# Three by-key banks in turn, and by-key and by-query score halves side by side, in an attention tower on one core

## The edit

Four edits are made together.

- By-key scores take the banks 4, 5 and 6 in turn. Since 16 matmul results a head are not a multiple of three, the loop over groups is unrolled by three, and bank numbers go by the head.
- In one step TensorE's order was: by-key (s, 1), by-key (s+1, 0), values, by-query upper, by-query lower. It is now: by-key (s, 1), by-query lower, values, by-query upper, by-key (s+1, 0). The wait for a free by-query bank stands ahead of the lower half, and each by-key matmul waits for one exponential.
- In the last group, the inverse sums of images 1 and 2 are loaded after the maxima of the second head are sent and no longer before, with a semaphore for each image. The first exponential of the gate runs one step earlier.
- GpSimd takes its two long-fulfilled waits ahead of those for the row maxima.

```diff
         def key_bank(head, s, j):
-            return S2A + (2 if j else s % 2)
+            return S2A + (NT * 2 * head + 2 * s + j) % 3
...
                     if last and u == 1:
-                        for b in range(B - 1):
-                            load_inverse(b)
+                        load_inverse(0)
...
+                    if last and u == 1:        # behind send_max_rows
+                        for b in range(1, B - 1):
+                            load_inverse(b)
...
+                pool.wait_ge(max_turned[v], g2 + 1)
+                pool.wait_ge(max_seq, k + 1)
                 pool.wait_ge(s1_reduced[0], g * (NT // 2) + NT // 2)
                 pool.wait_ge(s1_reduced[1], g * (NT // 2) + NT // 2)
-                pool.wait_ge(max_turned[v], g2 + 1)
-                pool.wait_ge(max_seq, k + 1)
...
-                        if last and (u, s) == (RING - 1, NT - 2):
+                        if last and (u, s) == (RING - 1, NT - 3):
                             act.wait_ge(gap_ready, 1)
...
-            with act.Fori(1, G // RING - 1) as it:
-                attend_act(it, False, False)
+            with act.Fori(1, G // RING - 1, 3) as it:
+                for n in range(3):
+                    attend_act(it + n, 1 + n, False, False)
...
+            def scores_lower(g, s, u):
+                pe.wait_ge(s1_reduced[s % 2], g * (NT // 2) + s // 2)
+                scores_by_query(g, s, u, 0)
+
             def scores_upper(g, s, u):
-                pe.wait_ge(s1_reduced[s % 2], g * (NT // 2) + s // 2)
-                scores_by_query(g, s, u, 1)
-
-            def scores_lower(g, s, u):
-                scores_by_query(g, s, u, 0).then_inc(s1_ready, 1)
+                scores_by_query(g, s, u, 1).then_inc(s1_ready, 1)
...
                     for s in range(NT):
-                        if s == NT - 1 and not end:
-                            pe.wait_ge(max_rows[v % 2][0], it * (2 * N_MAX_ROWS) + ((u + 1) // 2 + 1) * N_MAX_ROWS)
                         if s == 0:
                             pe.wait_ge(max_rows[u % 2][1], it * (2 * N_MAX_ROWS) + (u // 2 + 1) * N_MAX_ROWS)
-                        for j in range(2):
-                            pe.wait_ge(exp_done[j], g * NT + (s + 1))
-                        scores_by_key(s, u, 1)
-                        if s + 1 < NT:
-                            scores_by_key(s + 1, u, 0)
-                        elif not end:
-                            scores_by_key(0, v, 0)
+                        pe.wait_ge(exp_done[0], g * NT + (s + 1))
+                        scores_by_key(head, s, u, 1)
+
+                        def next_by_key():
+                            pe.wait_ge(exp_done[1], g * NT + (s + 1))
+                            if s + 1 < NT:
+                                scores_by_key(head, s + 1, u, 0)
+                            elif not end:
+                                pe.wait_ge(max_rows[v % 2][0],
+                                           it * (2 * N_MAX_ROWS) + ((u + 1) // 2 + 1) * N_MAX_ROWS)
+                                scores_by_key(head + 1, 0, v, 0)
+
+                        if ahead:
+                            scores_lower(g + 2, s, (u + 2) % RING)
+                        else:
+                            next_by_key()
                         if s == 0 and not start:
                             values(it, g - 1, NT - 2, (u - 1) % RING)
...
                         if ahead:
                             scores_upper(g + 2, s, (u + 2) % RING)
-                            scores_lower(g + 2, s, (u + 2) % RING)
+                            next_by_key()
```

More of the change, by code:

```diff
@@ L269, in vit_tower_kernel @@
         inverse_stored = [sem(f"inverse_stored{i}") for i in range(2)]
-        ao_loaded = [sem(f"ao_loaded{i}") for i in range(2)]
+        ao_loaded = [sem(f"ao_loaded{b}") for b in range(B)]
         ao_scaled = sem("ao_scaled")
@@ L311, in vit_tower_kernel, with key_bank @@
         S1A, S2A, PVB = 0, 4, 7
-        def key_bank(s, j):
-            return S2A + (2 if j else s % 2)
+        def key_bank(head, s, j):
+            return S2A + (NT * 2 * head + 2 * s + j) % 3
         Q_TERMS = (slice(0, 3), slice(3, 6, 2), slice(4, 5))
@@ L427, in load_sums @@
                                  o_scratch[NH * b:NH * (b + 1), 0:DH, HALF * j:HALF * (j + 1)]
-                                 ).then_inc(ao_loaded[b // (B - 1)], 16)
+                                 ).then_inc(ao_loaded[b], 16)
             def store_inverse(b):
@@ L656, in scale_attention @@
             def scale_attention(b):
-                pool.wait_ge(ao_loaded[b // (B - 1)], 4 * 16 * (1 if b == B - 1 else B - 1))
+                pool.wait_ge(ao_loaded[b], 4 * 16)
                 gp.tensor_tensor(ao_all[:, b, :], ao_all[:, b, :], inv_all[:, b, :], ALU.mult).then_inc(ao_scaled, 1)
@@ L790, in output_copy, with attend_act @@
                 A.activation(o_t[:, v % 2, :], ps[:, PVB, 0:2 * P], ACT.Copy).then_inc(o_copied[v], 1)
-            def attend_act(it, first, last):
+            def attend_act(it, group, first, last):
                 for u in range(RING):
@@ L800, in attend_act @@
                                 act.wait_ge(pv_done[s % 4], g * (NT // 4) + (s // 4 + 1))
-                            A.activation(probs[:, s % 4, HALF * j:HALF * (j + 1)], ps[:, key_bank(s, j), :],
+                            A.activation(probs[:, s % 4, HALF * j:HALF * (j + 1)], ps[:, key_bank(group * RING + u, s, j), :],
                                          ACT.Exp).then_inc(exp_done[j], 1)
@@ L804, in attend_act @@
                                 output_copy(it, g, u)
-                        if last and (u, s) == (RING - 1, NT - 2):
+                        if last and (u, s) == (RING - 1, NT - 3):
                             act.wait_ge(gap_ready, 1)
                             A.activation(e_gap[:, TILES[0]], gap[:, TILES[0]], ACT.Exp).then_inc(e_gap_ready, 1)
-            attend_act(0, True, False)
-            with act.Fori(1, G // RING - 1) as it:
-                attend_act(it, False, False)
-            attend_act(G // RING - 1, False, True)
+            attend_act(0, 0, True, False)
+            with act.Fori(1, G // RING - 1, 3) as it:
+                for n in range(3):
+                    attend_act(it + n, 1 + n, False, False)
+            attend_act(G // RING - 1, G // RING - 1, False, True)
             output_copy(G // RING, G, 0)
@@ L1463, in _, with scores_by_key @@
             pe.wait_ge(v_pad_ready, B)
-            def scores_by_key(s, u, j):
+            def scores_by_key(head, s, u, j):
                 corner = s == NT - 1 and j == 0
                 rows = slice(UPPER * j, UPPER * j + MAXROWS)
-                last = mm(ps[:, key_bank(s, j), :], k_ring[rows, u, P * s:P * (s + 1)],
+                last = mm(ps[:, key_bank(head, s, j), :], k_ring[rows, u, P * s:P * (s + 1)],
                           q_ring[rows, u, HALF * j:HALF * (j + 1)], start=True, stop=not corner)
@@ L1473, in scores_by_key @@
                     for i in range(PARTS):
-                        last = mm(ps[:, key_bank(s, j), 0:P], x_ring[:, u, i, :], flip_b[:, :], start=False,
+                        last = mm(ps[:, key_bank(head, s, j), 0:P], x_ring[:, u, i, :], flip_b[:, :], start=False,
                                   stop=(i == PARTS - 1))
@@ L1569, in _, with attend_pe @@
                       (3, 1): [(turn_logits, 0)], (3, 4): [(turn_norm, 1)]}
-            def attend_pe(it, first, last):
+            def attend_pe(it, group, first, last):
                 for u in range(RING):
-                    g = it * RING + u
+                    g, head = it * RING + u, group * RING + u
                     ahead = not (last and u >= RING - 2)
@@ L1582, in attend_pe @@
                         pe.wait_ge(max_rows[u][0], N_MAX_ROWS)
-                        scores_by_key(0, u, 0)
+                        scores_by_key(head, 0, u, 0)
                     for s in range(NT):
-                        if s == NT - 1 and not end:
-                            pe.wait_ge(max_rows[v % 2][0], it * (2 * N_MAX_ROWS) + ((u + 1) // 2 + 1) * N_MAX_ROWS)
                         if s == 0:
                             pe.wait_ge(max_rows[u % 2][1], it * (2 * N_MAX_ROWS) + (u // 2 + 1) * N_MAX_ROWS)
-                        for j in range(2):
-                            pe.wait_ge(exp_done[j], g * NT + (s + 1))
-                        scores_by_key(s, u, 1)
-                        if s + 1 < NT:
-                            scores_by_key(s + 1, u, 0)
-                        elif not end:
-                            scores_by_key(0, v, 0)
+                        pe.wait_ge(exp_done[0], g * NT + (s + 1))
[12 more added lines that the diff above has]
+                            next_by_key()
                         if s == 0 and not start:
@@ L1609, in attend_pe @@
                             stage(b)
[L1611 to L1614, removed]
+            attend_pe(0, 0, True, False)
```

(4 more changed lines are left out.)

## What the kernel has to compute

```python
h = tok_ref(x)        # q,k,v = x@W+b; y = ((gamma * (q k^T)) v) @ Wo + bo; PReLU
h = h + attn_ref(layernorm(h))
h = h + ffn_ref(layernorm(h))   # 8 experts, top 2 of them by softmax(top_vals)

# attn_ref: 8 heads of 8 features, so 4 x 8 = 32 heads of 1024 x 1024 scores
qkv = (x @ qkv_w + qkv_b).reshape(Bw, Nw, 3, nh, dh)
attn = jnp.einsum('bnhd,bmhd->bhnm', q * scale, k)
bias = jnp.transpose(rpb_table[rel_idx], (2, 0, 1))    # by relative position, clipped
attn = jax.nn.softmax(attn + bias[None], axis=-1)
out = jnp.einsum('bhnm,bmhd->bnhd', attn, v).reshape(Bw, Nw, Cd)
return out @ proj_w + proj_b
```

## The kernel as it stood

| what | value |
|---|---|
| time, median of 3 | 544.62 us (544.58 to 544.85) |
| the profiled execution's own time, its span | 543.22 us, 541.4 us |
| busy over the span: PE, DVE, ACT, POOL | 508.7, 448.7, 360.7, 101.1 us |
| busy from 300 to 400 us: PE, DVE, ACT | 99.88, 97.65, 91.84 us of 100 |
| one head in the steady part (`L930` at 304.86 and again at 314.44) | 9.58 us |
| mean granted TensorE clock | 0.975 |

### Profiler output for the unedited kernel

How to read it: one execution, slowest core, us unless ns; L and a number is a source line. 1 busy time by engine, 2 the same in 40 slices (tenths; PEclk the granted TensorE clock), 3 DMA queues, 4 the chain that set the end, 5 groups by cost and what they waited for, 6 DMA issues and landing times.

```text
span 541.4 us, 13018 instructions
## 1 busy us (share of the span) xinstructions
PE 508.7 (94%) x4152; PEld 170.5 (31%) x4156; DVE 448.7 (83%) x625; ACT 360.7 (67%) x643; POOL 101.1 (19%) x229
## 2 busy tenths in 40 slices
PE   7999898668999999999999999999998889999996
PEld 6233233221333333333333333333332332242221
DVE  2658687967999999999999999999999577787753
ACT  2011222456899998999999999999998576536442
POOL 9821013134010010100101011010110531211100
PEclk9999999965999999999999999999999899999999
DMA  7920269483233232332323223232243001000000
GB/s 248 269 74 2 54 209 253 128 242 118 58 92 82 69 88 77 88 82 68 88 72 90 80 73 83 72 92 79 75 135 93 22 12 44 12 19 2 19 21 19
DMA packets 53185, 47.39 MB, mean 88 GB/s; under 512 B 26298, under 2 KB 41123, under 8 KB 53155
## 3 DMA queue, kind: packets, MB, share of 16 engines
q1 hardware_dynamic: 53154, 47.00, 31.7%
HBM read 30.80 MB, written 16.70 MB: 88 GB/s over the span
## 4 chain that ended last, share of the span: by engine, by line
PE 77%; DVE 12%; issue 4%; ACT 2%; DMA 2%; POOL 1%; SPq 1%; DVEq 0%; POOLq 0%; ACTq 0%
PE ps L1485 23%; PE ps L1391 13%; PE ps L1470 11%; PE ps L1634 6%; PE ps L1660 6%; PE ps L1324 4%; PE ps L1313 4%; DVE nmax L927 4%; DVE gated L952 2%; PE ps L1474 1%; PE ps L1647 1%; DVE qk_rest L992 1%; ACT probs L801 1%; PE ps L1536 1%; PE ps L1293 1%
## 5 line engine op out<-in xcount | busy, mean ns | idle before, releaser
L801 ACT ACTIVATE probs<-ps 128x512 f32<-128x512 f32 x512 | 278.8, 598 | 36.5 <-PE ps L1470 24.3
L927 DVE TENSOR_REDUCE nmax<-ps 128x1 f32<-128x1024 f32 x210 | 241.7, 1214 | 8.2 <-PE ps L1391 7.6
L1485 PE MATMUL ps<-probs,v_ring 128*32 128x256 f32 x2048 | 165.3, 396 | 0.3 <-ACT o_t L790 0.3
L1470 PE MATMUL ps<-q_ring,k_ring 51*128 51x512 bf16 x512 | 102.4, 387 | 5.7 <-DMA q_ring<-maxima 3.7
L1391 PE MATMUL ps<-k_ring,q_ring 48*128 48x512 bf16 x480 | 95.5, 392 | 0.4
L1485 PEld LDWEIGHTS ps<-probs,v_ring 128*32 128x32 f32 x2048 | 40.7, 108 | 61.6 <-issue 32.7
L1223 DVE TENSOR_TENSOR probs<-probs,ps 128x1024 f32<-128x1024 f32 x32 | 39.0, 1220 | 20.0 <-PE ps L1647 13.6
L820 ACT ACTIVATE probs<-ps,wide_w 128x1024 f32<-128x1024 f32 x32 | 35.1, 1114 | 27.8 <-PE ps L1634 26.4
L1391 PEld LDWEIGHTS ps<-k_ring,q_ring 48*128 48x128 bf16 x480 | 23.2, 93 | 95.7 <-issue 64.4
L641 POOL TENSOR_TENSOR max_p<-nmax,zeros 128x8 bf16<-128x8 f32 x32 | 6.5, 202 | 249.3 <-DVE nmax L927 235.9
L952 DVE SCALAR_TENSOR_TENSOR gated<-ps,v_s,gamma_sb 128x1024 f32<-128x1024 f32 x32 | 40.7, 1281 | 14.1 <-PE ps L1313 13.6
(11 more groups left out here) (177 smaller groups left out, 404.3 us busy)
## 6 DMA issues: line engine op xcount, KB each, us to landing
k_ring<-qk_parts SPq DMA_DIRECT2D x64, 96.0 KB, 2.4
q_ring<-qk_parts SPq DMA_DIRECT2D x64, 96.0 KB, 2.4
gamma_sb<-gamma_t SPq DMA_DIRECT2D x4, 1024.0 KB, 10.6
v_padded<-v_pad SPq DMA_DIRECT2D x4, 1024.0 KB, 5.7
v_ring<-v_padded SPq DMA_DIRECT2D x32, 128.0 KB, 3.2
outputs<-o_t SPq DMA_DIRECT2D x32, 128.0 KB
qk_parts<-qk_h SPq DMA_DIRECT2D x8, 384.0 KB, 4.7
x_ring<-bias_parts SPq DMA_DIRECT2D x32, 96.0 KB, 3.0
```

Source lines behind the costliest of these rows:

```text
L801: A.activation(probs[:, s % 4, HALF * j:HALF * (j + 1)], ps[:, key_bank(s, j), :], ACT.Exp).then_inc(exp_done[j], 1)
L927: V.tensor_reduce(nmax[:, par, s:s + 1], scores, AX, ALU.max, negate=True).then_inc(s1_reduced[s % 2], 1)
L1470: last = mm(ps[:, key_bank(s, j), :], k_ring[rows, u, P * s:P * (s + 1)], q_ring[rows, u, HALF * j:HALF * (j + 1)], start=True, stop=not c ...
L1485: last = mm(ps[VC * j:VC * (j + 1), PVB, 0:2 * P], v_ring[:, u, m, :], probs[:, m % 4, 2 * P * j:2 * P * (j + 1)], start=(m == 0), stop=(m ...
```

## Forecast, written ahead of the run

The prediction took TensorE and VectorE, almost level at 9.58 us a steady head, as the bound. It summed 544.6 + 9 (longer heads) - 3.5 (moved loads) = 550 us and predicted 549.5 us, range 539 to 557.

## On the chip

New time over old: 1.0638, so slower.

The kernel after takes 578.18 us (577.06 to 580.74) against 544.6 us: ratio 1.0638, 95% interval 1.0609 to 1.0666, 33.6 us slower. The profiled execution took 577.06 us, its span is 575.3 us against 541.4 us, the mean granted TensorE clock 0.972 against 0.975. So the clock is not the cause. Ratios and intervals go by fast executions alone; one slow one occurred, 1080.2 us, among the ten of the kernel with only its loops unrolled.

A forecast was written before the change was run, and what follows sets the result against it.

The forecast's parts named there:

- A loss by the bank's loop: Steady heads: split by-query fill plus maximum takes 2.39 us per two steps, 0.3 us more a head, +9 us.
- corner and transpose: Steady heads: this work, formerly with slack beside the other engine, now partly adds, taking 9.6 us to 9.9 a head.
- No cheaper step: TensorE's steady step: matmul count and alternation between row halves stay, so the step stays at 1.15 us.
- Moved loads worth 3.5 us: Tail: the by-key matmul's 2.74 us wait behind maxima and the low clock after it go, some 3.5 us back.
- The strongest way to the other side: Steady heads: loop hides behind TensorE's 1.15 us step, tail gain remains, about 540 us; faster by over 0.2% given 0.30.

## Review

### Why the prediction was right in its direction and wrong in its size

**The main cause.** The kernel became 33.6 us slower, and most of it comes from TensorE's new order in a step: the lower by-query half ahead of the values, the upper half behind them. VectorE can start only when both are written, so each fill now contains the values' 0.57 us, and with two pairs of banks the loop of fill and maximum takes 2.59 us for two steps where TensorE alone needs 2.3. VectorE, which had been busy 97.6% of the steady part, then waits after every second maximum, 7.8 us in 90 us against 0.5. With this order alone put into the kernel before, a steady head took 10.67 us against some 9.63 and the kernel 568.70 us against 543.66, 25.0 us. Within the order, moving only the lower half back behind the values won 0.30 us of the 1.0 us a head, and 0.52 us where the output copy was early as well.

**A loss by the bank's loop: right in mechanism, too small.** The prediction added the loop up as 2.39 us (0.06 hand-over, 0.26 lower half, 0.57 values, 0.36 upper half to maximum, 1.14 maximum) and came to 9.6 us for eight steps, 9.9 with the corner, 0.3 us more a head and 9 us in all. Measured are 0.05 + 0.31 + 0.57 + 0.43 + 1.23 = 2.59 us. Three terms were short, by 0.05, 0.07 and 0.09 us, and two of them by their reading. The maximum was taken as the mean of five in a row, 1.14 us, but its bank comes free only when a single one, 1.23 us long, is over. The 0.36 us ran from a start in the chain of work (311.80) to a start in the timeline (312.16), and the two views do not always give a matmul the same start. The timeline of TensorE in the kernel before has the same fill at 311.73:

```profile
311.73 0.39 PE L1391 MATMUL ps<-k_ring,q_ring 48*128 48x512 bf16 x2
```

That makes 0.43 us, as in the kernel after. Four such loops make 10.36 us, and the remaining 0.29 us a head are about what had been allowed for corner and transpose, though some 0.1 us of it belongs to the late copy. Since TensorE's own 2.3 us hid all but 0.09 us of the predicted loop, an error of 0.2 us in 2.39 made the loss three times as large: 28.4 us for 28 heads.

**The late copy: left out.** ScalarE copies each head's output between two exponentials. The by-key half (s+1, 0) now comes behind the values, so the exponential ahead of the copy of the last output, and the copy, are late, and the values of step 2 wait 0.46 us for it. With the copy moved forward alone the kernel after took 571.11 us, with the lower half behind the values alone 570.63 us, with both 559.93 us; a steady head 10.50, 10.35 and 9.98 us against 10.65. The two delays lie in one loop. Of the 0.35 us that the last run still stands above 9.63, 0.27 us is that run's own order at the corner (the extra matmuls between the two by-key halves); the rest was not followed up.

**The unrolled loop: left out.** The prediction had no term for the longer loop body. At the one turn of the loop TensorE, ScalarE and VectorE stop; the intervals around it are 6.3 us longer than two steady heads. Unrolling alone, in the kernel before, took 548.43 us against 544.53, and doubled the instruction bytes that are moved (0.29 to 0.62 MB on one queue). In the kernel before, the body of one group turned five times without an interval above 9.87 us, and from 290 to 400 us the instruction queues moved nothing, against 13 packets with the loops unrolled. The Trainium skill, "Runtime: NRT & Kernel Launch", section "Instruction fetch mechanics", says that a taken branch to a target outside the current window of pages has to be fetched by DMA before execution goes on. The trace agrees as far as it goes: idle times of 2.21 and 3.65 us on ScalarE and TensorE with no semaphore behind them. That these are the fetch is inferred; no run measured the fetch itself.

**No cheaper step: right.** That the number of matmuls and their alternation between the row halves stay, and with them a step of 1.15 us, held: undisturbed steps take 1.11 and 1.14 us in the kernel after, and 1.11 to 1.15 us with the lower half back behind the values and the copy early. The Trainium skill, "TensorEngine Tiling (Array Packing)", section "Key Properties", says that tiles work independently. The trace agrees as far as it shows starts: an upper by-query and a by-key half of the kernel after start at 300.66 and 300.67 us.

**Moved loads worth 3.5 us: wrong.** In the last group TensorE's wait of 2.74 us for the maxima did go. But the moved loads alone took 544.62 us against 543.66, ratio 1.0013, interval 0.9994 to 1.0033: the wait turns up as 3.54 us before the transposes of the norm's output, behind GpSimd and VectorE, and the low clock moves with it (0.52, the 1.2 GHz level, from 435 to 441 us). The stretch behind the last head's first maximum did become 2.4 us shorter in the kernel after. That is not shown to come from the loads: in single profiles it was 3.4 us shorter with the new order alone and 3.2 us shorter with unrolling alone, both with no load moved and the second with heads as long as before. What sets it stays open; executions of the kernel before alone spread from 541.67 to 548.86 us.

**The range, 539 to 557 us,** was too narrow because it had no room for a loop 0.2 us longer, four times in each of 28 heads, nor for the stop. The strongest way to the other side, that the loop hides behind TensorE's step, would have needed it 0.3 us shorter than it was.

The parts run alone cost 25.0 us (order), 3.9 (unrolling) and nothing that shows (loads), 28.9 of 33.6 us. Over the 28 heads alone, where that last stretch plays no part, the profiles show 28.6 us for the order and 7.3 for the unrolling, together 36.0 against 34.7 in the kernel after. Banks in turn, the gate's exponential and GpSimd's waits were not run alone.

### What to carry to other kernels

Where a buffer is filled in two parts and the consumer needs both, everything between the parts is in the loop of the buffers. Add that loop up before reordering, from the release of the buffer to the consumer's start, with the length of a single instruction and not the mean of a row of them, and with all starts from one view. When it comes as close to the engines' own period as here (2.39 against 2.3 us), take the terms from a trace of that order or allow for each being short. Unroll a loop only after looking at what its turn costs and what its instruction traffic is: a longer body turned once can stop the engines longer than a short one turned five times. And follow a wait that you remove to the next chain: when two chains end close together, it may only change its place.

### What the runs showed of the hardware that I had not expected

- At the turn of the three-group loop ScalarE stopped for 2.2 and 3.2 us and TensorE for 3.7 us with no semaphore to wait for, and the heads around it took 6.3 to 7.4 us more in all; a low granted clock stood behind the stop (0.50 for 6 us, the 1.2 GHz level).
- Matmuls on all 128 rows between two matmuls on different halves part them: the step took 1.70 us against 1.43 with the same instructions.
- From the start of a fill's last matmul to the start of the maximum it was 0.43 us with the halves split (325.64 to 326.07) as with both started together (311.73 to 312.16), for a matmul of 0.39 us. The way back was 0.05 us, from the end of a maximum to the start of the next fill.
